# Retention's levels on closed-up pairs, summed in PSUM; a head's squares added on VectorE; three transfers moved

## What was changed

In retention, from the level of m = 4 on (`CLOSED = 3`) SyncE copies the blocks of `a` that a level uses into `closed`, two token tiles side by side in one 128 x 128 tile; the level of m = 2 is copied so from the masked `am`. ScalarE copies the first halves of `u` together, these alone are transposed, and each level has 8 products of 128 columns in place of 16 of 64. The products of the decays are added in PSUM, by a product with the identity for each of four chunks, so `yT` and the additions on VectorE and GpSimd are gone. VectorE adds the squares of a head's two chunks before the product with ones. In the second attention, `wq` comes in eight transfers in place of one; the context of a batch is reloaded behind units 0 and 2 of the batch before it in place of two batches ahead behind unit 7; the last computed-ahead unit goes from group 13 to 12, and the first output tile from 12 to 13.

```diff
+
+    CTX_AT = (0, 2)
...
-            if u == self.UNITS - 1 and p + 2 < B:
-
-                for i, dst in enumerate((self.ctx_hi, self.ctx_lo)):
-                    act.dma_start(dst[p % 2][:, :, :].bitcast(F32), self.ctx_d[self.ORDER[p + 2]][i]).then_inc(self.ctx_in[p % 2], 16)
+            if u in self.CTX_AT and 1 <= p < B - 1:
+
+
+                i, dst = self.CTX_AT.index(u), (self.ctx_hi, self.ctx_lo)
+                act.dma_start(dst[i][(p + 1) % 2][:, :, :].bitcast(F32),
+                              self.ctx_d[self.ORDER[p + 1]][i]).then_inc(self.ctx_in[(p + 1) % 2], 16)
...
-            TILE_AT = {12: 0, 14: 1}
+            TILE_AT = {13: 0, 14: 1}
...
-            LAST, FINAL = 11, 13
+            LAST = 12
...
-                return NC if G <= LAST or G == FINAL else 0
+                return NC if G <= LAST else 0
...
-                sp.dma_start(wq[:, :, :, :].bitcast(F32), self.w_q.rearrange("c p h n -> p c h n")).then_inc(w_in_q, 16)
+
+                for ch in range(n_ch):
+                    n = slice(ch * P, (ch + 1) * P)
+                    for h in range(2):
+                        sp.dma_start(wq[:, :, h, n].bitcast(F32),
+                                     self.w_q[:, :, h, n].rearrange("c p n -> p c n")).then_inc(wq_in[ch], 16)
...
-                pe.wait_ge(w_in_q, 16)
                 pe.wait_ge(zT_done, NT)
                 for ch in range(n_ch):
+                    pe.wait_ge(wq_in[ch], 32)
...
-                    if G - 2 == 12:
-                        update(TILE_AT[12])
+                    if G - 2 == 13:
+                        update(TILE_AT[13])
...
-        u, pref, yT = [sb(s, [P, NC, TOK]) for s in ("u", "pref", "yT")]
-        part = sb("part", [P, NC, TOK // 2])
+        u, pref = [sb(s, [P, NC, TOK]) for s in ("u", "pref")]
+        part = sb("part", [P, 2, NC, TOK // 2])
...
-        am = sb("am", [P, 2, NT * HEADS, P])
-        ut = sb("ut", [P, 2, NT, D])
+        am = sb("am", [P, CLOSED, NT * HEADS, P])
+        closed = sb("closed", [P, NL - CLOSED + 1, NT, P])
+        ut = sb("ut", [P, NT, D])
+        ut_closed = sb("ut_closed", [P, 2, NT // 2, D])
+
+        u_first = sq[:, :, :].rearrange("p c t -> p (c t)").rearrange("p (i c t) -> p i c t", i=2, c=NC)
...
-        PROJ, SUMS, PAIRS, UT, LEVEL, OUT = ((4, 5, 6, 7), (0, 1, 2, 3), (6, 7, 0, 1)), (4, 5), (2, 3), (0, 1), (4, 5, 6, 7), (0, 1, 2, 3)
+        PROJ, SUMS, PAIRS, UT, LEVEL = ((4, 5, 6, 7), (0, 1, 2, 3), (6, 7, 0, 1)), (4, 5), (2, 3), (0, 1), (2, 3)
+        SUM, OUT = (4, 5, 6, 7), (0, 1, 2, 3)
+
+        def group(t, h):
+
+            return 4 * (t % 2) + 2 * (t // 2) + h
+
+        def level(c):
+            return core.bank[LEVEL[c // 2]][:, (c % 2) * (TOK // 2):(c % 2 + 1) * (TOK // 2)]
...
+            def close_up(i):
+
+                m, k = LEVELS[i], i - CLOSED + 1
+                for odd in range(2):
+                    for at in range(0, P // 2, m):
+                        to = slice(P // 2 * odd + at, P // 2 * odd + at + m)
+                        sp.dma_start(closed[to, k, :, to],
+                                     a[2 * at:2 * at + m, 4 * odd:4 * odd + 4,
+                                       2 * at + m:2 * at + 2 * m]).then_inc(closed_in[k], 16)
+
+            sp.wait_ge(zero_done, 1)
+            sp.wait_ge(a_done, 2)
+            close_up(CLOSED)
+
+            sp.wait_ge(am_done, CLOSED)
+            m = LEVELS[CLOSED - 1]
+            for odd in range(2):
+                half = slice(P // 2 * odd, P // 2 * (odd + 1))
+                for j in range(m):
+                    sp.dma_start(closed[P // 2 * odd + j:P // 2 * (odd + 1):m, 0, :, half],
+                                 am[j:P:2 * m, CLOSED - 1, 4 * odd:4 * odd + 4, 0:P // 2]).then_inc(closed_in[0], 16)
+            for i in range(CLOSED + 1, NL):
+                close_up(i)
...
-                        pe.wait_ge(sq_done, NC)
                         pe.wait_ge(k_done, 2)
                         for h in range(HEADS):
-                            product(pe, core.bank[SUMS[h]][:, :], [(core.const("ones"), sq[:, CH * h + n, :])
-                                                             for n in range(CH)]).then_inc(ss_ps, 1)
+                            pe.wait_ge(sq_sum, h + 1)
+                            product(pe, core.bank[SUMS[h]][:, :],
+                                    [(core.const("ones"), sq[:, CH * h, :])]).then_inc(ss_ps, 1)
             pe.wait_ge(qv_done, 2 * NC)
-            for t in range(NT):
+            for t in (0, 2, 1, 3):
                 for h in range(HEADS):
-                    n = HEADS * t + h
+                    n = group(t, h)
                     last = product(pe, core.bank[PAIRS[n // 4]][:, (n % 4) * P:(n % 4 + 1) * P],
...
-            transpose_u(0)
-            for i, m in enumerate(LEVELS):
-                if 1 <= i < NL - 1:
-                    transpose_u(i)
-                k = max(i - 1, 0)
-                pe.wait_ge(ut_done, NT * (k + 1))
-                pe.wait_ge(am_done, i + 1)
+            def transpose_first_halves(k):
+
+                pe.wait_ge(first_done, k)
+                for w in range(NT // 2):
+                    pe.wait_ge(ut_done, NT - 2 + w + 1 + 2 * (k - 1))
+                    for c in range(NC):
+                        last = pe.transpose(core.bank[UT[w]][:, c * P:(c + 1) * P],
+                                            u_first[:, k % 2, c, w * P:(w + 1) * P], core.const("ident"))
+                    last.then_inc(ut_ps, 1)
+
+            def products(i):
+                if i < 2:
+                    pe.wait_ge(ut_done, NT)
+                    pe.wait_ge(am_done, i + 1)
+                else:
+                    pe.wait_ge(ut_done, NT + 2 * (i - 1))
+                    n = P // LEVELS[i] if i >= CLOSED else 2 * LEVELS[i]
+                    pe.wait_ge(closed_in[i - CLOSED + 1], 16 * n)
                 width = P if i == 0 else P // 2
                 for c in range(NC):
-                    if i:
-                        pe.wait_ge(part_done, NC * (i - 1) + c + 1)
-                    for t in range(NT):
-                        last = product(pe, core.bank[LEVEL[c]][:, t * width:(t + 1) * width],
-                                       [(ut[:, k % 2, t, c * P:(c + 1) * P],
-                                         am[:, i % 2, HEADS * t + c // CH, 0:width])])
-                    last.then_inc(y_ps, 1)
+                    if i >= 2 and c % 2 == 0:
+
+                        pe.wait_ge(part_done, 2 * (i - 2) + c // 2 + 1)
+                    out = core.bank[SUM[c]][:, :] if i == 0 else level(c)
+                    d = slice(c * P, (c + 1) * P)
+                    if i < 2:
+                        for t in range(NT):
+                            last = pe.matmul(out[:, t * width:(t + 1) * width], ut[:, t, d],
+                                             am[:, i, group(t, c // CH), 0:width], start=i > 0 or t == 0, stop=i > 0)
+                    else:
+                        for w in range(NT // 2):
+                            last = pe.matmul(out[:, w * P:(w + 1) * P], ut_closed[:, i % 2, w, d],
+                                             closed[:, i - CLOSED + 1, 2 * w + c // CH, :], start=True, stop=True)
+                    if i and c % 2:
+                        last.then_inc(y_ps, 1)
+
+            def add(i):
+
+                m = LEVELS[i]
+                for c in range(NC):
+                    pe.wait_ge(part_done, 2 * (i - 1) + c // 2 + 1)
+                    pe.matmul(second(core.bank[SUM[c]][:, :], m), core.const("ident"),
+                              part[:, i % 2, c, :].rearrange("p (n m) -> p n m", m=m),
+                              start=False, stop=i == NL - 1).then_inc(added, 1)
+
+            transpose_u()
+            products(0)
+            transpose_first_halves(1)
+            products(1)
+            for i in range(2, NL):
+                if i < NL - 1:
+                    transpose_first_halves(i)
+                products(i)
+                add(i - 1)
+            add(NL - 1)
...
                 if i > 2:
-                    act.wait_ge(part_done, NC * (i - 1))
+                    act.wait_ge(part_done, 2 * (i - 2))
                 m = LEVELS[i]
                 act.activation(psec[:, i % 2, :, :].rearrange("p c (n m) -> p (c n) m", m=m),
-                               second(pref[:, :, :], m), ACT.Copy).then_inc(psec_done, 1)
+                               second(pref[:, :, :].rearrange("p c t -> p (c t)"), m), ACT.Copy).then_inc(psec_done, 1)
...
-            for k in range(NL - 1):
-                for t in range(NT):
-                    act.wait_ge(ut_ps, NT * k + t + 1)
-                    if t == 0 and k >= 2:
-                        act.wait_ge(y_ps, NC * k)
-                    act.activation(ut[:, k % 2, t, :], core.bank[UT[t % 2]][:, :], ACT.Copy).then_inc(ut_done, 1)
+            for t in range(NT):
+                act.wait_ge(ut_ps, t + 1)
```

(110 more changed lines are left out.)

## The program it belongs to

```python
def _L1_xattn_ref(H, T, mask, Wq, Wk, Wv, Wo):       # 16 heads of 32
    q = shape(H @ Wq, Lq) * dph ** (-0.5)
    k = shape(T @ Wk, Lkv)
    v = shape(T @ Wv, Lkv)
    ...
    attn = jax.nn.softmax(scores)
    out = jnp.einsum('bhqk,bhkd->bhqd', attn, v)
    return out @ Wo

def _L1_attn_ref(x, Wq, Wk, Wv, Wo, W_gamma, b_gamma, W_lambda, b_lambda):   # 2 heads of 256
    q, k, v = (heads(Wq), heads(Wk), heads(Wv))
    k = k / jnp.maximum(jnp.linalg.norm(k, axis=-1, keepdims=True), 1e-12)
    gamma = jax.nn.sigmoid(Wg * k + bg)
    lam = jax.nn.sigmoid(Wl * k + bl)
    rho = (1.0 - lam) * gamma
    def step(S, inp):
        q_t, k_t, v_t, r_t = inp
        rho_col = r_t[:, :, None, :]
        outer = v_t[:, :, :, None] * k_t[:, :, None, :]
        S = rho_col * S + (1.0 - rho_col) * outer
        y_t = jnp.einsum('bhv,bhvk->bhk', q_t, S)
        return (S, y_t)
    ...
    return out @ Wo.T
```

## Where the time went without the edit

| what | us |
|---|---|
| median of 3 runs | 1110.85 (1109.49 to 1111.16) |
| profiled execution: its own time | 1108.09 |
| profiled execution: its span | 1106.3 |
| PE busy in the span | 1080.6 |
| PE busy from 985 to 1007 us | 21.31 of 22.00 |
| PE busy from 1007 to 1050 us (retention's levels) | 38.92 of 43.00 |
| ScalarE copies the first half of the token pairs' products; the second | 1006.27; 1008.06 to 1008.66 |
| PE starts on one level's products; on the next one's | 1028.56; 1034.36 |
| PE transposes two token tiles of `u` in a level (8 blocks) | 1.04 |
| VectorE multiplies four chunks of products in a level | 1.41 |
| PE starts on retention's output projection | 1049.25, after 1.85 idle |

### Profiler output for the unedited kernel

One profiled execution on the slowest core, in us unless ns is written; L12 is line 12 of the kernel. 1 busy time (PEld: TensorE's weight loads), 2 busy tenths in 40 slices (PEclk: granted clock), 3 DMA queues, 4 the chain that ended last, 5 costly groups with the idle time before them and its releaser, 6 DMA issues. The chain is left out here.

```text
span 1106.3 us, 18504 instructions
## 1 busy us (share of the span) xinstructions
PE 1080.6 (98%) x7460; PEld 845.7 (76%) x7460; DVE 542.9 (49%) x1156; ACT 470.5 (43%) x897; POOL 253.0 (23%) x246
## 2 busy tenths in 40 slices
PE   9999999999999999999999999899999999899998
PEld 7777777777777777778977888667677776678876
DVE  5322322222223554354547322676745788647865
ACT  4643333355554333351102222276426677535521
POOL 0012434300000000060452664087002000074400
PEclk9999999999999999999999999999999999999999
DMA  8135555652423433251722231564376553350031
GB/s 315 53 135 221 195 216 191 236 208 94 174 96 107 131 112 111 102 198 33 286 80 81 76 95 39 209 218 144 136 272 234 216 211 116 140 185 1 1 150 41
DMA packets 63893, 162.10 MB, mean 147 GB/s; under 512 B 5952, under 2 KB 15552, under 8 KB 58176
## 3 DMA queue, kind: packets, MB, share of 16 engines
q1 hardware_dynamic: 52576, 131.29, 34.0%
q10 hardware_dynamic: 11232, 29.63, 7.3%
HBM read 111.61 MB, written 49.28 MB: 145 GB/s over the span
## 5 line engine op out<-in xcount | busy, mean ns | idle before, releaser
L243 PE MATMUL bank<-ahead_ctx_hi,ahead_w_hi 128*128 128x512 f32 x384 | 156.8, 408 | 1.0 <-ACT ahead_staging L362 0.4
L243 PE MATMUL bank<-ahead_ctx_hi,ahead_w_lo 128*128 128x512 f32 x384 | 150.1, 391 | 0.0
L243 PE MATMUL bank<-ahead_ctx_lo,ahead_w_hi 128*128 128x512 f32 x384 | 149.8, 390 | 0.0
L987 DVE COPY xa_q_all<-bank 128x128 f32<-128x128 f32 x32 | 9.3, 290 | 209.4 <-PE bank L743 209.4
L243 PE MATMUL bank<-xa_wv_hi,ahead_ctx_hi 128*128 128x512 f32 x256 | 100.0, 391 | 0.4 <-ACT xa_k L495 0.4
L243 PE MATMUL bank<-xa_wv_hi,ahead_ctx_lo 128*128 128x512 f32 x256 | 99.6, 389 | 0.0
L243 PE MATMUL bank<-xa_wv_lo,ahead_ctx_hi 128*128 128x512 f32 x256 | 99.6, 389 | 0.0
L500 ACT ACTIVATE xa_v<-bank 128x512 f32<-128x512 f32 x64 | 38.4, 600 | 128.6 <-PE bank L243 128.5
L243 PEld LDWEIGHTS bank<-ahead_ctx_hi,ahead_w_hi 128*128 128x128 f32 x384 | 72.2, 188 | 19.1 <-issue 2.6
L243 PEld LDWEIGHTS bank<-ahead_ctx_hi,ahead_w_lo 128*128 128x128 f32 x384 | 72.1, 188 | 15.6
L362 ACT ACTIVATE ahead_staging<-bank 128x512 f32<-128x512 f32 x64 | 38.0, 594 | 107.0 <-PE bank L243 90.8
(11 more groups left out here) (331 smaller groups left out, 2394.9 us busy)
## 6 DMA issues: line engine op xcount, KB each, us to landing
ahead_staging<-in_ff_w SPq DMA_DIRECT2D x32, 512.0 KB, 4.7
ahead_kv_d<-ahead_staging ACTq DMA_DIRECT2D x64, 256.0 KB, 2.4
xa_kv<-ahead_kv_d SPq DMA_DIRECT2D x16, 1024.0 KB, 7.4
tiles_d<-ahead_staging SPq DMA_DIRECT2D x20, 512.0 KB, 3.9
xa_ctx_raw<-in_ctxT SPq DMA_DIRECT2D x32, 256.0 KB, 3.5
ahead_ctx_d<-ahead_ctx_hi SPq DMA_DIRECT2D x6, 1024.0 KB, 4.7
ahead_ctx_d<-ahead_ctx_lo SPq DMA_DIRECT2D x6, 1024.0 KB, 6.6
ahead_ctx_hi<-ahead_ctx_d ACTq DMA_DIRECT2D x6, 1024.0 KB, 6.3
```

What stands on the lines that cost most here:

```text
L243: last = pe.matmul(out, lhsT[i], rhs[j], start=start and n == 0, stop=stop and n == 2)
L987: dve.tensor_copy(q_all[:, 2 * g:2 * g + 2, S * b:S * b + S], core.bank[BO][:, 0:2 * S].rearrange("p (c s) -> p c s", c=2)).then_inc(o_don ...
```

## Measured

| | before | after |
|---|---|---|
| median, us (7 runs each) | 1110.24 | 1116.54 |
| profiled execution: its time, span | 1108.09, 1106.3 | 1117.64, 1115.8 |
| TensorE busy | 1080.6 | 1078.8 |
| retention, from the copy of the second half of the pairs to the first product of the output projection | 1008.06 to 1049.25: 41.2 | 1007.77 to 1060.42: 52.7 |

A forecast was written before the change was run, and what follows sets the result against it. The prediction took TensorE to bound the kernel, busy for 1080.6 of 1106.3 us. It summed 5.6 (joints) + 1.8 (squares) + 1.0 (levels' end) = 8.4 us gained, so 1102.5 us, with 1097 to 1109 us in 8 cases of 10.

The forecast's parts named there:

- 36 small issues at 0.47 us take 17 us: Retention, level of m = 2: small transfers delay it, 17 us against TensorE's arrival after about 13; levels neither gain nor lose.
- the chain through VectorE and ScalarE: Retention's levels: steps on `u` and `pref`, copies and parts, about 6.0 us, become the limit over TensorE's 4.7 us.
- The wait of 1.85 us ahead of the output projection: End of retention's levels: TensorE's wait there was to shrink by about 1 us, counted as 1.0 us gained.
- 5.6 us back at the joints: TensorE's waits for staging (2.2 us), the last values (2.3) and `wq` (2.1): 5.6 of 6.6 us expected back.
- Four product instructions less, 1.8 us, for the squares: Squares: eight product instructions take 3.6 us; half of them go, saving 1.8 us.
- The rival, transfers slower than their issues or a lower clock in each level, 1115 us: Retention: much slower small transfers, or six levels at 8 us in place of 5.8, cost 13 us; slower: chance 0.07.
- retention's levels with their end: Retention: the levels were to give neither gain nor loss, and the wait at their end 1.0 us.

## Looking back

### Why the prediction was wrong

The prediction was 1102.5 us, faster; measured were 1116.54 us against 1110.24. The main cause: the changed kernel copies blocks of token pairs with 64 small transfers, all issued by SyncE in turn, and the four that the level of m = 2 needs stand behind the 32 of m = 4. Those 32 took 21.7 us to issue, so TensorE stood idle for 14.3 us and then ran for 3.75 us at 1.2 GHz what takes 1.95 us at 2.4 GHz. With the transfers left out the kernel took 1104.73 us; with all of them kept and issued by two queues it took 1103.40 us. With all of them on one queue but a quarter of the bytes in each, TensorE still stood for 12.3 us: the issues in line cost the time, not the bytes.

- *36 small issues at 0.47 us take 17 us, where TensorE arrives after about 13; the levels end where they did.* This step failed. The rate came from loads of 512 KB, 3.79 us for eight. The small transfers took 0.68 us each: 21.7 + 2.6 = 24.3 us. TensorE came after 11.4 us (1008.45 to 1019.85), and about 1.3 us passed between the last issue's end and its start. Without the transfers that level waits 1.2 us, so 13 us of wait and 1.8 us of low clock were missed; a part came back in the later levels, and retention took 52.7 us with the transfers on one queue and 39.4 without them. Even by its own numbers, 17 against 13 and a landing behind it, the step should have charged 4 us or more; it took them as hidden.
- *In each level the chain through VectorE and ScalarE, about 6.0 us, takes over from TensorE's 4.7.* Right in kind: with the transfers left out a level took 5.70 us (5.80 before), and TensorE, with 4.95 us of work, waited about 1.1 us in four of them. Closing up, and adding in PSUM, then gave 1.8 us, 39.4 against 41.2 us from the pairs' copy to the output projection: 1.4 us ahead of the products of m = 1, 0.4 us in the levels of m = 1 to 8, and nothing behind them.
- *The wait of 1.85 us ahead of the output projection shrinks by about 1 us.* The wait shrank by more, to 0.1 us, and gave nothing: from the start of the products of m = 16 to the projection it is 9.1 us in the kernel before and in the one without the transfers. The additions, now TensorE's own work, fill the time.
- *5.6 us back at the joints.* Too much: the kernel before with the moved transfers and the last unit's place alone gained 3.1 us (1107.14 us). The waits for staging (2.2 us of 2.6) and for the last values (2.3 us) went, but a new one of 0.8 us for the residual came near the second, and the wait for the query's weights stayed at 2.7 to 2.8 us, with a stretch at 1.2 GHz behind it. With those weights in one transfer the same kernel took 1109.76 us; a moved context reload now runs beside them, but how much of this it explains is not shown.
- *Four product instructions less, 1.8 us, for the squares.* In the trace the group shrank from eight in 3.6 us to four in 1.9 us; this was not timed by itself. In the two traces the changed kernel reached the copy of the pairs 0.3 us sooner than before (1007.77 against 1008.06), not the 7.4 us of joints and squares together. Low-clock stretches around 820 and 967 us, which the trace before does not have, lie on that way. But the traced execution before was 2.2 us faster than its kernel's median and the changed one 1.1 us slower, so single traces do not give this gain.
- *The rival, transfers slower than their issues or a lower clock in each level, 1115 us.* Slower had a chance of 0.07. The time came near, by luck: the rival's sum is six levels at 8 us each, and what came was one stand in the queue. The transfers of m = 2 landed 1.9 us after their issue, and with the transfers left out the clock was full in every level, though TensorE waited about 1.1 us in four.

Apart from the transfers' delay the sum was nearly right, in part by chance: with the transfers on two queues the kernel gained 7.1 us and without them 5.5, where 8.4 were forecast. The joints were put 2.5 us too high and retention's levels with their end 0.8 us too low.

### What to carry to other kernels

Count small transfers by their issues, at a rate measured on small transfers, and ask at which place in its queue each level's own transfers stand: they are ready only when everything ahead of them has been issued. Issuing first what is needed first was not enough: with the four transfers of m = 2 ahead, the next two levels stood for 15.6 and 5.3 us. A second queue took 13 us off here, and no byte less was moved. And where a chain through two engines sets a level's time, taking work off the third gives only the difference, 0.1 us a level here from m = 2 to 8.

### What the runs showed of the hardware

The small copies inside SBUF cost their queue more in each issue than one large load did. Here are the issues of the changed kernel from 1005 to 1055 us (count, size and, where the view gives it, median us to landing) and the durations of the issues (ns, min/median/max):

```profile
rn_closed<-rn_a SPq DMA_DIRECT2D x32, 0.2 KB
rn_closed<-rn_a SPq DMA_DIRECT2D x16, 1.0 KB
rn_closed<-rn_am SPq DMA_DIRECT2D x4, 32.0 KB, 1.9
```

```profile
L2222 SPq DMA_DIRECT2D rn_closed<-rn_a x60: 589/631/850, 1008.5 to 1051.7; - x60
L2235 SPq DMA_DIRECT2D rn_closed<-rn_am x4: 604/610/674, 1030.2 to 1032.2; - x4
```

An issue took 0.63 us for 0.2 KB and 0.60 us for 16 KB, and 0.37 us for the 2 MB of `wq` in one transfer; a quarter of the bytes brought it to 0.58 us. From one start to the next it was 0.68 us. GpSimd's issues took 0.57 us. What of a transfer's shape sets this I did not separate. Eight issues for `wq` took SyncE 11.6 us (the longest 4.9 us), where one had taken 0.4: an issue can also hold its issuer up for a while. The clock: with waits of about 1.1 us in every 5.7 us, in the kernel without the transfers, the granted clock of the levels stayed at 1.00; in the stand of 14.3 us it fell to 0.50, and the 16 product instructions behind it took 1.8 us more.
